# Queries' inverse roots moved into the exp's scale, keys' inverse roots into VectorE's weighing

### What does this kernel compute?

```python
q, k = l2norm(q) * qs, l2norm(k) * ksc            # 16 heads of 64
q = q * cos * scale + rotate_half(q) * sin * scale
k = k * cos * inv + rotate_half(k) * sin * inv
sim = einsum('bhwie,bhwje->bhwij', bq, bk2) * 8.0  # windows of 32 queries, 64 keys
sim = where(mask, -finfo.max, sim)
attn = softmax(sim, -1)
out = einsum('bhwij,bhwje->bhwie', attn, bv2)
```

### What does the change do?

GpSimd's product `weights` is gone, with its entry `W` in the four lists. VectorE's weighing now takes the keys' inverse roots straight from `rk_row` and multiplies by -1 in the same instruction. The row maximum follows, and a new small instruction (one element a window) makes the exp's bias from it. The queries' inverse root is the exp's scale, a column of 128 numbers. The rest of the lists is unchanged.

```diff
-    POOL=("n0 uq n1 uk jq jk n0+ W",
-          "uq uk jq n1 jk W n0+",
-          "uq n1 uk jk jq W n0+",
-          "uq uk jq jk W n1"))
+    POOL=("n0 uq n1 uk jq jk n0+",
+          "uq uk jq n1 jk n0+",
+          "uq n1 uk jk jq n0+",
+          "uq uk jq jk n1"))
...
             def exps(i, p):
...
-                    n = act.activation(seg, seg, ACT.Exp, bias=low[:, par, p, w:w + 1], scale=-1.0)
+                    n = act.activation(seg, seg, ACT.Exp, bias=low[:, par, p, w:w + 1],
+                                       scale=rn[:, par, p, qa - ka + w:qa - ka + w + 1])
...
             def norms(i):
...
-                need(v, w_ok, i - 1)
+                need(v, e_ok, 2 * i - 2)
...
             def weigh(i, p):
...
-                v.wait_ge(w_ok, i + 1)
+                v.wait_ge(rk_ok, i + 1)
...
-                v.tensor_tensor(mine, bank(4 + p)[:, 0:64 * nq].rearrange("p (w c) -> p w c", c=64), weights[:, p, 0:nq, :],
-                                ALU.mult).then_inc(x_ok, 1)
+                a = rk_row[g][:, p, qa:e, :]
+                keys = bass.AP(a.tensor, a.offset, [list(a.ap[0]), [W, nq], [1, 2 * W]])
+                v.scalar_tensor_tensor(mine, bank(4 + p)[:, 0:64 * nq].rearrange("p (w c) -> p w c", c=64), -1.0, keys,
+                                       ALU.mult, ALU.mult).then_inc(x_ok, 1)
                 v.wait_ge(x_ok, 2 * i + p + 1)
-                v.tensor_reduce(low[:, par, p, 0:nq], mine, AX.X, ALU.min).then_inc(low_ok, 1)
+                v.tensor_reduce(most[:, par, p, 0:nq], mine, AX.X, ALU.max).then_inc(m_ok, 1)
+                v.wait_ge(m_ok, 2 * i + p + 1)
+                v.scalar_tensor_tensor(low[:, par, p, 0:nq], most[:, par, p, 0:nq], -1.0, rn[:, par, p, qa - ka:e - ka],
+                                       ALU.mult, ALU.mult).then_inc(low_ok, 1)
...
-            def outer(i):
-
-                _, g, par, ka, qa, e = place(i)
-                nq = e - qa
-                a = rk_row[g][:, :, qa:e, :]
-                rows = bass.AP(a.tensor, a.offset, [list(a.ap[0]), [(NWIN + 1) * W, 2], [W, nq], [1, 2 * W]])
-                pool.wait_ge(rk_ok, i + 1)
-                need(pool, x_ok, 2 * i)
-                pool.tensor_tensor(weights[:, :, 0:nq, :], rows,
-                                   rn[:, par, 0:2, qa - ka:e - ka].unsqueeze(3).broadcast_to([128, 2, nq, 2 * W]), ALU.mult).then_inc(w_ok, 1)
```

More of the change, by code:

```diff
@@ L139, in gated_stack_kernel @@
         root_a, root_t = sb("root_a", [128, 4 * MAXW]), sb("root_t", [128, 4 * MAXW])
-        weights = sb("weights", [128, 2, MAXW, 2 * W])
-        low, psums, rd = (sb(n, [128, 2, 2, MAXW]) for n in ("low", "psums", "rd"))
+        most, low, psums, rd = (sb(n, [128, 2, 2, MAXW]) for n in ("most", "low", "psums", "rd"))
         hbias = sb("hbias", [128, 2, 2, HN])
@@ L207, in gated_stack_kernel @@
         ss_mm, ss_tr, rs, rk_ok = (sem(n) for n in ("ss_mm", "ss_tr", "rs", "rk_ok"))
-        s_mm, w_ok, x_ok, low_ok, e_ok, ps_ok, d_ok, pt_ok = (
-            sem(n) for n in ("s_mm", "w_ok", "x_ok", "low_ok", "e_ok", "ps_ok", "d_ok", "pt_ok"))
+        s_mm, x_ok, m_ok, low_ok, e_ok, ps_ok, d_ok, pt_ok = (
+            sem(n) for n in ("s_mm", "x_ok", "m_ok", "low_ok", "e_ok", "ps_ok", "d_ok", "pt_ok"))
         o_mm, o_ev, on_ok, rr_ok, y_mm, y_add = (sem(n) for n in ("o_mm", "o_ev", "on_ok", "rr_ok", "y_mm", "y_add"))
@@ L709, in exps @@
             def exps(i, p):
-                _, _, par, _, qa, e = place(i)
+                _, _, par, ka, qa, e = place(i)
                 nq = e - qa
@@ L898, in weigh @@
             def weigh(i, p):
-                _, _, par, _, qa, e = place(i)
+                _, g, par, ka, qa, e = place(i)
                 nq = e - qa
                 v.wait_ge(s_mm, 2 * i + p + 1)
-                v.wait_ge(w_ok, i + 1)
+                v.wait_ge(rk_ok, i + 1)
                 mine = P[par][:, 64 * nq * p:64 * nq * p + 64 * nq].rearrange("p (w c) -> p w c", c=64)
-                v.tensor_tensor(mine, bank(4 + p)[:, 0:64 * nq].rearrange("p (w c) -> p w c", c=64), weights[:, p, 0:nq, :],
-                                ALU.mult).then_inc(x_ok, 1)
+                a = rk_row[g][:, p, qa:e, :]
+                keys = bass.AP(a.tensor, a.offset, [list(a.ap[0]), [W, nq], [1, 2 * W]])
+                v.scalar_tensor_tensor(mine, bank(4 + p)[:, 0:64 * nq].rearrange("p (w c) -> p w c", c=64), -1.0, keys,
+                                       ALU.mult, ALU.mult).then_inc(x_ok, 1)
                 v.wait_ge(x_ok, 2 * i + p + 1)
-                v.tensor_reduce(low[:, par, p, 0:nq], mine, AX.X, ALU.min).then_inc(low_ok, 1)
+                v.tensor_reduce(most[:, par, p, 0:nq], mine, AX.X, ALU.max).then_inc(m_ok, 1)
+                v.wait_ge(m_ok, 2 * i + p + 1)
+                v.scalar_tensor_tensor(low[:, par, p, 0:nq], most[:, par, p, 0:nq], -1.0, rn[:, par, p, qa - ka:e - ka],
+                                       ALU.mult, ALU.mult).then_inc(low_ok, 1)
             def turn(i, p):
@@ L1184, in _ @@
             steps = dict(n0=(normalise, -1, 0), n1=(normalise, -1, 1), uq=(sine, 1, 0), uk=(sine, 1, 1),
-                         jq=(join, 1, 0), jk=(join, 1, 1), W=(outer, 1), WW=(outer, 0))
+                         jq=(join, 1, 0), jk=(join, 1, 1))
             pool.wait_ge(ld_rot, 16)
@@ L1192, in _ @@
                 join(0, t)
-            outer(0)
             for g in range(4):
```

### Where does the old version spend its time?

The page is one execution under the profiler, slowest core; times in us unless marked ns, Lnnn a source line. Parts: engine busy times, 40 slices in busy tenths (PEclk is TensorE's granted clock), DMA queues, the critical chain, the costliest instruction groups (busy, mean ns, idle before and its releaser), DMA issues.

```text
span 614.7 us, 20725 instructions; the slowest of 8 cores (604.3 to 614.7 us)
## 1 busy us (share of the span) xinstructions
PE 448.4 (73%) x8865; PEld 344.6 (56%) x8865; DVE 431.6 (70%) x1180; ACT 235.1 (38%) x509; POOL 277.1 (45%) x186
## 2 busy tenths in 40 slices
PE   0804789776887688787787687777877778786784
PEld 0501224565666577666675575666655667575673
DVE  7524962968757958858868866688676796758743
ACT  1310257443262363263355243532534335354232
POOL 9341101666336447346456246373362733546410
PEclk9966589898898897898898887978989879889777
DMA  7353002300300110300110201103011000000000
GB/s 191 87 68 119 0 2 74 101 4 2 106 2 3 37 36 3 104 2 3 37 37 17 90 3 37 36 2 106 2 36 36 3 2 4 2 3 2 2 3 10
DMA packets 19989, 21.71 MB, mean 35 GB/s; under 512 B 1444, under 2 KB 18515, under 8 KB 19827
## 3 DMA queue, kind: packets, MB, share of 16 engines
q1 hardware_dynamic: 19659, 20.01, 11.7%
q0 software_dynamic: 240, 0.39, 0.5%
HBM read 18.67 MB, written 0.52 MB: 31 GB/s over the span
## 4 chain that ended last, share of the span: by engine, by line
issue 32%; DVE 24%; PE 19%; POOL 17%; DMA 5%; ACT 1%; SPq 1%; POOLq 0%; DVEq 0%; ACTq 0%
PE PS L343 19%; POOL temps L1153 8%; DMA kst<-oT 4%; POOL oT L1181 4%; POOL qr L1162 2%; DVE root_t L811 2%; DVE mx L1103 2%; DVE temps L876 2%; POOL kr L1162 2%; POOL weights L1172 2%; DVE temps L915 1%; DVE rstd L804 1%; DVE qr L867 1%; DVE kr L867 1%; DVE psums L922 1%
## 5 line engine op out<-in xcount | busy, mean ns | idle before, releaser
L1153 POOL TENSOR_TENSOR temps<-temps,rot_sb 128x768 f32<-128x768 f32 (+5 forms) x48 | 96.0, 2011 | 84.6 <-ACT temps L693 84.5
L715 ACT ACTIVATE temps<-temps,low 128x64 f32<-128x64 f32 x256 | 66.4, 339 | 74.2 <-DVE low L908 74.2
L343 PE MATMUL PS<-xa,slab 128*128 128x192 f32 (+5 forms) x384 | 73.1, 341 | 17.5 <-DVE xa L1013 6.2
L343 PE MATMUL PS<-V,temps 32*32 32x64 f32 x4064 | 79.8, 234 | 7.7 <-DVE temps L915 5.0
L343 PEld LDWEIGHTS PS<-V,temps 32*32 32x32 f32 x4064 | 69.6, 117 | 21.7 <-issue 15.2
L343 PEld LDWEIGHTS PS<-xa,slab 128*128 128x128 f32 x384 | 62.4, 198 | 25.7 <-issue 15.3
L693 ACT ACTIVATE temps<-PS,par_all 128x768 f32<-128x768 f32 (+5 forms) x48 | 41.9, 874 | 88.4 <-PE PS L343 47.9
L1162 POOL TENSOR_TENSOR kr<-kr,temps 128x768 f32<-128x768 f32 (+5 forms) x24 | 41.9, 1745 | 63.1 <-DVE kr L867 43.5
L1181 POOL TENSOR_TENSOR oT<-oT,rd_row 128x384 f32<-128x384 f32 (+4 forms) x48 | 47.6, 996 | 48.9 <-DVE oT L939 48.9
L1172 POOL TENSOR_TENSOR weights<-rk_row,rn 128x768 f32<-128x768 f32 (+4 forms) x24 | 31.9, 1331 | 79.9 <-DVE rk_row L894 79.9
L736 ACT ACTIVATE hid<-PS,hbias 128x192 f32<-128x192 f32 (+9 forms) x36 | 14.4, 401 | 114.3 <-PE PS L343 114.2
(11 more groups left out here) (127 smaller groups left out, 784.7 us busy)
## 6 DMA issues: line engine op xcount, KB each, us to landing
slab<-qkv SPq DMA_DIRECT2D x6, 1536.0 KB, 8.5
wo_sb<-wo SPq DMA_DIRECT2D x6, 512.0 KB, 4.1
w_sb<-w SPq DMA_DIRECT2D x6, 341.0 KB
rot_sb<-rot SPq DMA_DIRECT2D x1, 896.0 KB, 12.1
kst<-oT SPq DMA_DIRECT2D x6, 128.0 KB
w_sb<-w SPq DMA_DIRECT2D x6, 128.0 KB
slab<-scr_q SPq DMA_DIRECT2D x1, 648.0 KB
kst<-oT POOLq DMA_DIRECT2D x3, 128.0 KB, 7.2
```

The costliest lines, as they stand in the source:

```text
L343: return pe.matmul(o, l, r, start=start, stop=stop, **k)
L715: n = act.activation(seg, seg, ACT.Exp, bias=low[:, par, p, w:w + 1], scale=-1.0)
L1153: pool.tensor_tensor((uq, uk)[t][:, :, 0:n], (qE, kE)[t][:, :, 0:n], rot_sb[:, 2 * t + 1:2 * t + 2, W * ka:W * e].broadcast_to([128, GP, n ...
```

### How fast was the old version?

| | before |
|---|---|
| time, median of 3 runs | 618.39 us (617.41 to 619.39) |
| profiled execution, slowest core | span 614.7 us |
| PE / DVE / ACT / POOL busy | 448.4 / 431.6 / 235.1 / 277.1 us |
| chain that ended last, by engine | issue 32%, DVE 24%, PE 19%, POOL 17%, DMA 5% |
| of it, POOL's `weights` | 2% |
| from 200 to 500 us: DVE / PE / POOL busy per 100 us | 72 to 77 / 77 to 79 / 47 to 53 us |

### What was predicted before the run?

No single engine was taken to bound the kernel; the chain hops between VectorE, TensorE and GpSimd. A gain of 0.27 us a part, 3.2 in all, less 1 given back: 618.4 - 3.2 + 1 = 616.2 us, range 608 to 625.

### Did it help?

The kernel now needs 2.1% more time.

| | before | after |
|---|---|---|
| time, median | 617.9 us (617.1 to 619.39) | 632.0 us (630.47 to 633.11) |
| ratio after/before | | 1.0214, 95% interval 1.0181 to 1.0248 |
| profiled execution, slowest core | 614.7 us | 629.0 us |
| mean span of the eight cores | 610.5 us | 625.1 us |
| mean of the cores' granted TensorE clocks | 0.864 | 0.860 |

A forecast was written before the change was run, and what follows sets the result against it.

The forecast's parts named there:

- A small one of 0.145 us, 0.19 with its gap: On VectorE behind each of 48 weighings: the added small instruction takes 0.145 us, 0.19 with its gap by estimate.
- VectorE's half microsecond in a part's other item mostly fits into waits: In the item not ahead of the output projection, VectorE's extra work mostly fits into ScalarE and TensorE waits; 1 us charged.
- its other side: Small SBUF-only instructions stretched by GpSimd: VectorE pays 19 us, half on the path, about 625 us; slower had chance 0.31.
- The exps cost the same, since they already read a bias column: On ScalarE: the exps, already reading a bias column, cost no more after the change.
- the exps have slack before they are transposed: Behind the exps on ScalarE: their results have slack before being transposed; no size given.
- each weighing is dearer by about 0.06 us: On VectorE: each of 48 weighings, as a scalar_tensor_tensor, costs about 0.06 us more (395 against 336 ns at 192 elements).
- a part gains 0.77 us by GpSimd's relief: Ahead of the output projection's addition: VectorE's 9.3 us idle in 12 parts, 0.77 each, is gained before 0.5 of costs.

### Why was the prediction wrong?

**The main cause is the small instruction that VectorE got behind each row maximum.** Without it (and so without the subtraction of the row maximum), and with everything else of the change in place, the kernel took 615.5 us, ratio to before 0.997 (0.9933 to 1.0007); with it 632.0, ratio 1.0214. With the exp's scale a constant, which leaves out the queries' inverse roots, the ratio was 1.0198 with it and 0.9917 without. It costs 15 to 17 us, give or take 4 by the intervals. Its own busy time is 19.8 us, and VectorE was busy for 13 us more in all.

**"A small one of 0.145 us, 0.19 with its gap": this is the step that failed most.** It was priced by undisturbed instructions of the same kind, on 32 partitions. On 128 it took 161 ns at its shortest, and 414 on average, because it reads two SBUF tensors while GpSimd is at work. VectorE and then GpSimd of the changed kernel, core 6:

```profile
496.83 1.69 DVE L912 SCALAR_TENSOR_TENSOR low<-most,rn 128x6 f32<-128x6 f32 x1
498.44 0.94 DVE L867 TENSOR_TENSOR qr<-temps,rot_sb 128x768 f32<-128x768 f32 x1
```

```profile
496.69 1.81 POOL L1158 TENSOR_TENSOR temps<-temps,rot_sb 128x768 f32<-128x768 f32 x1
```

GpSimd's product runs to 498.50 us, and the small instruction, with six elements a partition, ends at 498.52. Without the small instruction the cosine product behind it was held up instead. VectorE and then GpSimd, with the instruction left out, core 6:

```profile
485.38 2.45 DVE L867 TENSOR_TENSOR qr<-temps,rot_sb 128x768 f32<-128x768 f32 x1
```

```profile
485.21 1.82 POOL L1155 TENSOR_TENSOR temps<-temps,rot_sb 128x768 f32<-128x768 f32 x1
```

So the wait itself is partly only passed on: the cosine product's mean falls from 1271 ns to 919 when the small instruction is there (slowest core of each kernel). VectorE was busy for 432.0 us without the instruction, 438.9 with it reading PSUM (161 ns each, never held up), and 445.0 with it reading SBUF; the ratios were 0.997, 1.0085 and 1.0214. The holding up costs 1.3%, 8 us. The Trainium skill, "SBUF — State Buffer", section "SBUF: two separate sides", says that a VectorE instruction with two SBUF inputs and a GpSimd instruction that reads SBUF exclude each other for the whole instruction. The traces agree: 1.69 us for what takes 0.16, ending with GpSimd's product.

**That VectorE's half microsecond in a part's other item mostly fits into waits: too low as well.** The sum charged the small instruction 0.19 us in both halves of the item ahead of the output projection, 4.6 us over 12 parts, and for the other item most of 1 us, so some 5 in all. Reading PSUM, at the length that was forecast for it, it cost 7 us for 6.9 us more of VectorE's time: all of it is on the path. VectorE works through a fixed order, and the addition behind the output projection, the variance and the feed-forward layer stand behind the two weighings. With the exps released ahead of the small instruction the kernel still took 629.8 us, ratio 1.0147 (1.0076 to 1.0218): the loss is mostly in VectorE's order, not in later exps.

**The prediction had the holding up as its other side, and priced it at 625 us by putting half of VectorE's extra 19 us on the path.** The mechanism was right; slower had a chance of 0.31. Measured, nearly all of it counts.

**"The exps cost the same, since they already read a bias column": wrong, and the profile before had it.** ScalarE's groups of the kernel before, shapes apart, with a scale column and without one:

```profile
L693 ACT ACTIVATE temps<-PS,par_all 128x768 f32<-128x768 f32 x28 | 25.2, 900 | 51.1 <-DVE kr L867 29.4 <-PE PS L343 21.7
L701 ACT ACTIVATE temps<-PS 128x768 f32<-128x768 f32 x28 | 22.6, 808 | 0.0
```

A column more is 92 ns, and the exps went from 339 to 431 ns, 23.5 us over 256 of them. The Trainium skill, "ScalarE: Activation LUTs", section "What ACT_TABLE_LOAD costs", puts each pointer operand at about 93 ns; the traces agree. On the time it bears little, some 3 us. In the kernel before, the column alone gave 621.0 us, ratio 1.0058 (1.0018 to 1.0099). Without the small instruction the ratio was 0.997 with the column and 0.9917 without. With the small instruction the two were 1.0214 and 1.0198, no difference that shows. That the exps have slack before they are transposed held for the most part.

**That each weighing is dearer by about 0.06 us: wrong.** It took 510 ns before and after. The 0.06 was read from instructions that also read a scalar from a column; that the column is the reason was not tested by itself.

**That a part gains 0.77 us by GpSimd's relief, before VectorE's costs are taken off: too high.** That is 9.3 us over 12 parts. With the product gone and both costs taken out the kernel took 611.9 us, ratio 0.9917 (0.9881 to 0.9953), which is 5 us, 2 to 7 by the interval.

The forecast of -2 us was +14. By these measurements, as an estimate, the 16 us between them are 8 for the holding up, 2 for what is on the path of the small instruction's own length, 3 for the exps' column and 3 for the relief less the weighings.

**TensorE's clock was lower with the small instruction; how much of the loss that is stays open.** Averaged over the cores it was 0.860 with it and 0.880 without. For the same 8865 matmuls TensorE was busy for 457.7 us with it and for 444.4 without, so as an estimate the clock stands behind anything from nothing to 13 us of the loss. The ninth of the 12 parts is the one in which the two kernels differ most. From the addition of the output projection to that of the feed-forward layer it took, median of the eight cores, 19.6 us without the small instruction at a mean granted clock of 0.83, and 21.8 us with it at 0.75. From there to the next output projection it was 17.2 us at 0.97 against 20.4 at 0.82. TensorE of the changed kernel, core 6, and then its windows (busy times of the engines, granted clock, DMA):

```profile
511.67 0.74 PE L342 MATMUL PS<-rstd_row,const_sb 32*128 32x96 f32 x2 [3.08 <-DVE rstd_row L980]
512.34 2.78 PE L342 MATMUL PS<-V,temps 32*32 32x64 f32 x96
```

```profile
508.00:510.00 2.00, 0.59 (x44) 0.43 (x32) 1.93 (x10) 0.00 (x0) 0.00 (x0) 1.00 0.02 4
510.00:512.00 2.00, 0.33 (x2) 0.33 (x2) 1.90 (x14) 0.00 (x0) 0.00 (x0) 0.76 0.00 0
512.00:514.00 2.00, 2.00 (x66) 1.83 (x69) 1.83 (x11) 0.00 (x0) 0.00 (x0) 0.50 0.04 8
...
526.00:528.00 2.00, 2.00 (x17) 1.81 (x20) 0.56 (x1) 1.16 (x3) 1.25 (x1) 0.50 0.00 0
528.00:530.00 2.00, 1.83 (x60) 1.46 (x56) 1.55 (x5) 2.00 (x7) 1.67 (x3) 0.97 0.01 4
```

The same work without the small instruction, core 6:

```profile
500.14 0.46 PE L342 MATMUL PS<-rstd_row,const_sb 32*128 32x96 f32 x2 [0.73 <-DVE rstd_row L977]
500.53 1.54 PE L342 MATMUL PS<-V,temps 32*32 32x64 f32 x96
```

```profile
500.00:502.00 2.00, 1.86 (x98) 1.67 (x98) 1.83 (x12) 0.00 (x0) 0.00 (x0) 1.00 0.04 8
```

And in the kernel before, core 6:

```profile
503.36 0.74 PE L343 MATMUL PS<-rstd_row,const_sb 32*128 32x96 f32 x2 [3.11 <-DVE rstd_row L975]
504.02 2.78 PE L343 MATMUL PS<-V,temps 32*32 32x64 f32 x96
```

```profile
506.00:508.00 2.00, 2.00 (x39) 1.83 (x32) 0.83 (x2) 0.08 (x1) 1.68 (x2) 0.57 0.00 0
508.00:510.00 2.00, 1.57 (x44) 1.16 (x47) 0.94 (x3) 1.25 (x4) 0.75 (x1) 1.00 0.00 0
```

In the changed kernel TensorE waits 3.08 us for VectorE's inverse deviation, the granted clock falls from 1.00 to 0.50 (from 2.4 to 1.2 GHz), and the same 96 matmuls take 2.78 us instead of 1.54. But the kernel before has such a wait too, 3.11 us, and the same 2.78 us behind it. In all 12 parts TensorE's idle time at this place was 32.8 us before, 32.1 in the changed kernel and 31.8 without the small instruction. So the small instruction did not make these waits longer. What differs is how long the low level lasted: in the kernel before the clock was back at 1.00 from 508 us on, in the changed kernel only from about 528. Why was not found, and no run changed the clock without VectorE's work.

### What carries over to other kernels?

An instruction of six elements is priced by what may run beside it: look at the longest and the mean of its kind in the trace, not at the shortest, and where it reads two SBUF tensors beside a busy GpSimd, count on waiting out GpSimd's instruction. Part of such a wait is only passed on from the instruction behind it, so take the engine's whole busy time to see what is new. Work moved from an engine with slack to the in-order engine that others wait for cost its full length here: 6.9 us more of VectorE's time cost 7 us, and 13 us cost 15. An operand that turns from a constant into a column has its price too, to be read from two rows that differ in just that.

### What did the runs show of the hardware that was not expected?

- A scalar_tensor_tensor of six elements a partition took up to 1.80 us with both tensors in SBUF, and 157 to 164 ns in all 48 cases with one of them in PSUM.
- A scalar_tensor_tensor over 192 to 448 elements that reads PSUM and SBUF costs the same 510 ns on average as a tensor_tensor, and GpSimd didn't hold it up: the longest of 48 took 625 ns.
- After a wait of TensorE of 3.1 us the granted clock was at 0.50 until about 508 us in one kernel and, after the same wait in another, for some 16 us.
- 23.5 us more of ScalarE's work cost 3.6 us; 13 us more of VectorE's cost 15.
